# Masked source and target scores summed in PSUM in two slopes, VectorE keeping the larger of each pair

**Profile.** One profiled execution on the slowest core, in us unless ns is written; L12 is line 12 of the kernel. 1 busy time (PEld: TensorE's weight loads), 2 busy tenths in 40 slices (PEclk: granted clock), 3 DMA queues, 4 the chain that ended last, 5 costly groups with the idle time before them and its releaser, 6 DMA issues. The chain is left out here.

```text
span 4400.1 us, 77111 instructions
## 1 busy us (share of the span) xinstructions
PE 3398.0 (77%) x17592; PEld 2285.8 (52%) x17593; DVE 2918.2 (66%) x5843; ACT 2058.8 (47%) x4324; POOL 1826.4 (42%) x2018
## 2 busy tenths in 40 slices
PE   7887303777887888777873588888888289999998
PEld 5666202555555555555542355555555156666666
DVE  5666833999999999999985576666666233333333
ACT  3332614788878877777872122232322023333333
POOL 0000044777776767677772243443433112222222
PEclk8888555999999999999997789898989589999999
DMA  2221213444444544444576112121220432222221
GB/s 66 63 67 55 90 59 87 119 123 122 121 126 121 124 118 122 118 121 121 126 112 154 45 38 63 38 67 48 53 59 26 157 107 32 33 33 34 34 32 28
DMA packets 383506, 358.70 MB, mean 82 GB/s; under 512 B 169267, under 2 KB 342965, under 8 KB 382948
## 3 DMA queue, kind: packets, MB, share of 16 engines
q1 hardware_dynamic: 297524, 178.07, 16.1%
q0 software_dynamic: 68944, 161.55, 15.5%
q10 hardware_dynamic: 16704, 15.45, 1.3%
HBM read 281.34 MB, written 73.61 MB: 81 GB/s over the span
## 5 line engine op out<-in xcount | busy, mean ns | idle before, releaser
L746 POOL DMA_INDIRECT g_got<-t_table,g_idx x896 | 1007.4, 1124 | 266.9 <-issue 246.5
L890 PE MATMUL g_acc_ps<-g_got,g_sel 128*128 128x260 f32 x1792 | 476.1, 412 | 181.8 <-DVE g_got L1335 135.3
L1278 DVE TENSOR_TENSOR_SCAN m_h<-m_decay,m_state,m_drive 128x448 f32<-128x448 f32 x448 | 502.7, 1163 | 10.4 <-issue 3.5
L890 PEld LDWEIGHTS g_acc_ps<-g_got,g_sel 128*128 128x128 f32 x1792 | 355.7, 203 | 295.1 <-issue 224.6
L2361 PE MATMUL e_h_ps<-e_w,e_xT 128*128 x848 | 401.8, 597 | 29.8 <-SPq L2311 29.8
L2384 PE MATMUL e_y_ps<-e_w,e_hT 128*128 x1696 | 383.8, 379 | 0.8 <-DVE e_y L2502 0.8
L829 PE MATMUL m_y_ps<-m_hc,m_ident 128*128 128x448 f32 x896 | 381.7, 548 | 1.0 <-DVE m_hc L1286 1.0
L2384 PEld LDWEIGHTS e_y_ps<-e_w,e_hT 128*128 128x128 f32 x1696 | 314.0, 190 | 39.7 <-issue 1.4
L199 POOL DMA_INDIRECT t_xs<-r_xrows,r_rank_i x49 | 47.7, 974 | 604.4 <-DVE r_rank_i L489 589.8
L1025 ACT ACTIVATE m_decay<-m_dt,m_a_neg 128x448 f32<-128x448 f32 x448 | 273.3, 659 | 48.2 <-DMA g_target<-in_targets 16.2
L2331 POOL COPY e_at<-e_who 128x1 int32 (+1 forms) x106 | 19.2, 181 | 666.4 <-ACT e_wy L2434 661.8
(11 more groups left out here) (419 smaller groups left out, 7201.8 us busy)
## 6 DMA issues: line engine op xcount, KB each, us to landing
g_target<-in_targets SPq DMA_DIRECT2D x448, 128.0 KB
e_w<-in_ffn_W SPq DMA_DIRECT2D x16, 1024.0 KB, 10.8
g_got<-t_table,g_idx POOLq DMA_INDIRECT x896
e_rows<-t_xd ACTq DMA_DIRECT2D x106, 130.0 KB, 2.1
g_idx<-in_edges SPq DMA_DIRECT2D x448, 2.0 KB
t_table<-p_tab SPq DMA_DIRECT2D x14, 462.0 KB, 4.5
p_x<-in_xT SPq DMA_DIRECT2D x14, 448.0 KB, 5.2
t_xnT<-p_xn SPq DMA_DIRECT2D x14, 448.0 KB, 2.7
```

The source lines that it names most:

```text
L746: nc.gpsimd.indirect_dma_start(out=got[:, q, m, :], out_offset=None, in_=t["table"], in_offset=bass.IndirectOffsetOnAxis(ap=idx[:, q, m, 0 ...
L890: last = nc.tensor.matmul(acc_ps[:, b, 0:D + HEADS], sel[:, s % 2, b * PAIR + m, :], got[:, q, b * PAIR + m, 0:D + HEADS], start=(m == 0), ...
L1278: nc.vector.tensor_tensor_scan(h_t[:, k, :], decay[s % 2][:, k, :], drive[:, k, :], state[:, k, s:s + 1], ALU.mult, ALU.add).then_inc(scan ...
```

**Starting point.**

| | before |
|---|---|
| time, median of 3 runs | 4398.98 us (4398.97 to 4408.35) |
| profiled execution, its own time | 4402.53 us |
| its span | 4400.1 us |
| joined stage, from its first score matmul to its last logits | 735.6 to 2345.0 us |
| VectorE busy, 1100 to 2200 us | 1033.52 us |
| TensorE busy, 1100 to 2200 us | 890.54 us |
| ScalarE busy, 1100 to 2200 us | 862.94 us |
| GpSimd busy, 1100 to 2200 us | 781.45 us |
| fp32 weight load before the sum by target (L890) | 203 ns, 1792 records for 896 matmuls |

**Computes.**

```python
proj = (x @ gat_w.T).reshape(n, NH, FOUT)
s_src = jnp.sum(proj * gat_a_src, -1)
s_tgt = jnp.sum(proj * gat_a_tgt, -1)
e = jax.nn.leaky_relu(s_src[src] + s_tgt[tgt], 0.2)
exp_e = jnp.exp(e - jnp.max(e))
denom = jax.ops.segment_sum(exp_e, tgt, num_segments=n)
attn = exp_e / (denom[tgt] + 1e-16)
agg = jax.ops.segment_sum(proj[src] * attn[:, :, None], tgt, num_segments=n)
...
_, y = lax.scan(step, jnp.zeros((xc.shape[1], D_STATE), xs.dtype), (dA, dBx, Cm))
```

**Change tried.** The code table on chip gets four layers instead of three, and eight columns instead of five: for each head the target score (slope 1) and a fifth of it (slope 0.2), in three bf16 parts, and a layer ahead of them that holds 2^100 in all columns. TensorE first writes -2^100 into the bank by a product of ones, adds the four layers through the one-hot (an edge of the tile gets its 2^100 back), and then adds the gathered source scores by two fp32 matmuls, with the identity and with a fifth of it. VectorE takes the larger of the two slopes of each head by one reduce, at the start of its step; the score sum, the leaky step and the masking go. TensorE waits for the gather of quad s + 2 in step s, where VectorE waited for that of quad s + 1.

```diff
-CODE = HEADS + 1
+SLOPES = 2
+CODE = HEADS * SLOPES
+LAYERS = PARTS + 1
 BIG = 2.0 ** 100
...
-        code = sb(nc, ctx, "g_code", [P, NT, PARTS, CODE], BF16)
-        left = sb(nc, ctx, "g_left", [P, NT, HEADS])
+        code = sb(nc, ctx, "g_code", [P, NT, LAYERS, CODE], BF16)
+        left = sb(nc, ctx, "g_left", [P, NT, CODE])
+        fifth = sb(nc, ctx, "g_fifth", [P, P])
+        ones_h = sb(nc, ctx, "g_ones_h", [1, P], BF16)
+        minus_big = sb(nc, ctx, "g_minus_big", [1, QUAD * CODE], BF16)
...
-            nc.gpsimd.memset(code[:], 0.0).then_inc(pool_set, 1)
-            pool.wait_ge(pool_set, START + 1)
-            nc.gpsimd.memset(code[:, :, 0, HEADS:], BIG).then_inc(pool_set, 1)
+            nc.gpsimd.memset(code[:, :, 0, :], BIG).then_inc(pool_set, 1)
+            nc.gpsimd.memset(ones_h[:], 1.0).then_inc(pool_set, 1)
+            nc.gpsimd.memset(minus_big[:], -BIG).then_inc(pool_set, 1)
             nc.gpsimd.memset(emax[:], -BIG).then_inc(zeroed, 1)
...
+                q, n = slot_use(g, s)
                 pe.wait_ge(selT_ok, START + quad_no(g, s) + 1)
-                pe.wait_ge(gz_ok, START + quad_no(g, s))
                 pe.wait_ge(logit_ok, START + quad_no(g, s))
+                nc.tensor.matmul(st_ps[:, 0:QUAD * CODE], ones_h[:], minus_big[:], start=True, stop=False)
                 for m in range(QUAD):
-                    for n in range(PARTS):
-                        last = nc.tensor.matmul(st_ps[:, m * CODE:(m + 1) * CODE], selT[:, s % 2, m * P:(m + 1) * P],
-                                                code[:, bass.ds(tiles[m // PAIR], 1), n, :].rearrange("p i c -> p (i c)"),
-                                                start=(n == 0), stop=(n == PARTS - 1))
+                    for k in range(LAYERS):
+                        nc.tensor.matmul(st_ps[:, m * CODE:(m + 1) * CODE], selT[:, s % 2, m * P:(m + 1) * P],
+                                         code[:, bass.ds(tiles[m // PAIR], 1), k, :].rearrange("p i c -> p (i c)"), start=False, stop=False)
+                pe.wait_ge(got_in[q], 16 * QUAD * (n + 1))
+                slopes = st_ps[:, 0:QUAD * CODE].rearrange("p (m h l) -> p m h l", m=QUAD, h=HEADS)
+                nc.tensor.matmul(slopes[:, :, :, 0], ident[:], got[:, q, :, D:D + HEADS], start=False, stop=False)
+                last = nc.tensor.matmul(slopes[:, :, :, 1], fifth[:], got[:, q, :, D:D + HEADS], start=False, stop=True)
                 last.then_inc(st_mm, 1)
...
             target_scores(0, 0)
             turn_one_hot(0, 0, (nabs_ok, START + 2))
+            turn_one_hot(0, 1, None)
             target_scores(0, 1)
-            turn_one_hot(0, 1, None)
...
+                slopes = left[:].rearrange("p i (h l) -> p i h l", h=HEADS)
+                nc.vector.tensor_scalar(slopes[:, :, :, 0], score[:, :, HEADS:], 1.0, None, ALU.mult).then_inc(code_ok, 1)
+                nc.vector.tensor_scalar(slopes[:, :, :, 1], score[:, :, HEADS:], 0.2, None, ALU.mult).then_inc(code_ok, 1)
+                dve.wait_ge(code_ok, START + 5)
                 for n in range(PARTS):
-                    nc.vector.tensor_copy(code[:, :, n, 0:HEADS], piece).then_inc(code_ok, 1)
-                    dve.wait_ge(code_ok, START + 4 + 2 * n)
+                    nc.vector.tensor_copy(code[:, :, n + 1, :], left[:]).then_inc(code_ok, 1)
+                    dve.wait_ge(code_ok, START + 6 + 2 * n)
                     if n < PARTS - 1:
-                        nc.vector.tensor_tensor(left[:], piece, code[:, :, n, 0:HEADS], ALU.subtract).then_inc(code_ok, 1)
-                        dve.wait_ge(code_ok, START + 5 + 2 * n)
-                        piece = left[:]
+                        nc.vector.tensor_tensor(left[:], left[:], code[:, :, n + 1, :], ALU.subtract).then_inc(code_ok, 1)
+                        dve.wait_ge(code_ok, START + 7 + 2 * n)
...
-            st = st_ps[:, 0:QUAD * CODE].rearrange("p (j c) -> p j c", c=CODE)
-
-            def score_sum(g, s):
+            def logits(g, s):
                 if not there(g, s):
                     return
                 q, n = slot_use(g, s)
                 dve.wait_ge(st_mm, START + quad_no(g, s) + 1)
-                dve.wait_ge(got_in[q], 16 * QUAD * (n + 1))
-                if there(g, s - 1):
-                    dve.wait_ge(lr_ok, START + quad_no(g, s - 1) + 1)
-                    dve.wait_ge(logit_ok, START + quad_no(g, s - 1) + 1)
-                nc.vector.tensor_tensor(z[:], got[:, q, :, D:D + HEADS], st[:, :, 0:HEADS], ALU.add).then_inc(gz_ok, 1)
-
-            def leaky(g, s):
-                if not there(g, s):
-                    return
-                dve.wait_ge(gz_ok, START + quad_no(g, s) + 1)
-                nc.vector.scalar_tensor_tensor(lr[:], z[:], 0.2, z[:], ALU.mult, ALU.max).then_inc(lr_ok, 1)
-
-            def logits(g, s):
-                if not there(g, s):
-                    return
-                q, n = slot_use(g, s)
-                dve.wait_ge(lr_ok, START + quad_no(g, s) + 1)
                 if there(g, s - RING):
                     dve.wait_ge(exp_ok, START + quad_no(g, s - RING) + 1)
                 dve.wait_ge(emax_ok, START + n)
-                nc.vector.scalar_tensor_tensor(logit[:, q].rearrange("p (m h) -> p m h", m=QUAD),
-                                               st[:, :, HEADS:].to_broadcast([P, QUAD, HEADS]), BIG, lr[:],
-                                               ALU.subtract, ALU.add).then_inc(logit_ok, 1)
+                nc.vector.tensor_reduce(logit[:, q], st_ps[:, 0:QUAD * CODE].rearrange("p (n l) -> p n l", l=SLOPES), AX.X, ALU.max).then_inc(logit_ok, 1)
...
                     ahead = after(g, s + 1)
-                    score_sum(*ahead)
+                    logits(*ahead)
                     weigh(g, s)
-                    leaky(*ahead)
                     drives(g, s)
-                    logits(*ahead)
                     scan(g, s, 0)
                     scan(g, s, 1)
...
+            nc.vector.tensor_scalar(fifth[:], ident[:], 0.2, None, ALU.mult).then_inc(skip_ok, 1)
```

More of the change, by code:

```diff
@@ L583, in stage_both @@
         selT = sb(nc, ctx, "g_selT", [P, 2, QUAD * P], BF16)
-        z = sb(nc, ctx, "g_z", [P, QUAD, HEADS])
-        lr = sb(nc, ctx, "g_lr", [P, QUAD, HEADS])
         logit = sb(nc, ctx, "g_logit", [P, RING, QUAD * HEADS])
@@ L617, in stage_both @@
         target_in = sems(nc, ctx, "g", "target_in0 target_in1")
-        sel_ok, away_ok, selT_ok, turn_mm, st_mm, gz_ok, lr_ok, logit_ok, emax_ok, exp_ok, weighed, weighed_act = sems(
-            nc, ctx, "g", "sel_ok away_ok selT_ok turn_mm st_mm gz_ok lr_ok logit_ok emax_ok exp_ok weighed weighed_act")
+        sel_ok, away_ok, selT_ok, turn_mm, st_mm, logit_ok, emax_ok, exp_ok, weighed, weighed_act = sems(
+            nc, ctx, "g", "sel_ok away_ok selT_ok turn_mm st_mm logit_ok emax_ok exp_ok weighed weighed_act")
         acc_mm, acc_ok = (sems(nc, ctx, "g", f"{n}0 {n}1") for n in ("acc_mm", "acc_ok"))
@@ L936, in _ @@
             pe.wait_ge(pick_ok, START + 1)
-            pe.wait_ge(skip_ok, START + 3)
+            pe.wait_ge(skip_ok, START + 4)
             pe.wait_ge(dve_set, START + TABLES + 8)
-            pe.wait_ge(code_ok, START + 8)
+            pe.wait_ge(code_ok, START + 10)
             target_scores(0, 0)
             turn_one_hot(0, 0, (nabs_ok, START + 2))
+            turn_one_hot(0, 1, None)
             target_scores(0, 1)
-            turn_one_hot(0, 1, None)
             spread_b(0, 0, 0)
@@ L1226, in codes @@
             def codes():
-                dve.wait_ge(pool_set, START + 2)
-                piece = score[:, :, HEADS:]
+                dve.wait_ge(pool_set, START + 3)
+                slopes = left[:].rearrange("p i (h l) -> p i h l", h=HEADS)
+                nc.vector.tensor_scalar(slopes[:, :, :, 0], score[:, :, HEADS:], 1.0, None, ALU.mult).then_inc(code_ok, 1)
+                nc.vector.tensor_scalar(slopes[:, :, :, 1], score[:, :, HEADS:], 0.2, None, ALU.mult).then_inc(code_ok, 1)
+                dve.wait_ge(code_ok, START + 5)
                 for n in range(PARTS):
-                    nc.vector.tensor_copy(code[:, :, n, 0:HEADS], piece).then_inc(code_ok, 1)
-                    dve.wait_ge(code_ok, START + 4 + 2 * n)
+                    nc.vector.tensor_copy(code[:, :, n + 1, :], left[:]).then_inc(code_ok, 1)
+                    dve.wait_ge(code_ok, START + 6 + 2 * n)
                     if n < PARTS - 1:
-                        nc.vector.tensor_tensor(left[:], piece, code[:, :, n, 0:HEADS], ALU.subtract).then_inc(code_ok, 1)
-                        dve.wait_ge(code_ok, START + 5 + 2 * n)
-                        piece = left[:]
+                        nc.vector.tensor_tensor(left[:], left[:], code[:, :, n + 1, :], ALU.subtract).then_inc(code_ok, 1)
+                        dve.wait_ge(code_ok, START + 7 + 2 * n)
             def convolve(g, k):
@@ L1387, in _ @@
             dve.wait_ge(zeroed, START + 3)
-            score_sum(0, 0)
```

(1 more changed line is left out.)

**Forecast.** VectorE was taken to pace most steps, TensorE and ScalarE those projecting the next chunk. Some 6 of 16 steps save 1 us a chunk, less 0.5 us: 7 us over 14 chunks, less 2 us set-up, 4394 us; range 4358 to 4430.

**After the run.** Run time went up by 1.1%.

| | before | after |
|---|---|---|
| time, median | 4398.98 us | 4448.78 us (4445.90 to 4456.52) |
| ratio to before | | 1.0113, interval 1.0096 to 1.0130 |
| profiled execution, its own time | 4402.53 us | 4456.52 us |
| its span | 4400.1 us | 4454.8 us |
| VectorE busy, 1100 to 2200 us | 1033.52 us | 972.28 us |

The kernel became slower by 1.1%. All of it lies in the joined stage: from the first to the last drive product there it takes 1653.5 us (748.75 to 2402.22) instead of 1597.9 us (751.91 to 2349.85), 55.5 us more, and the spans of the two profiled executions differ by 54.7 us. (The profiled execution of the changed kernel is its longest of four; the medians differ by 49.8 us.)

The account below looks back on a forecast made before the run.

Parts of the forecast that it names:

- VectorE is busy for 94% and paces most steps: Joined stage, 1100 to 2200 us: VectorE sets the pace, except in steps projecting the next chunk, paced by TensorE and ScalarE.
- The saving is 0.17 us a step, 38 us in all: Joined stage: three small VectorE operations become one, saving 0.17 us a step, 38 us if every step gave it.
- TensorE's addition is 0.65 to 1.05 us a step: Joined stage: five bf16 matmuls, 0.24 us, and two fp32 ones with four loads of 0.1 to 0.2 us each.
- It hides where TensorE waits 1.41 us for ScalarE: Steps also projecting the next chunk: TensorE's added 0.65 to 1.05 us hides in its wait, but VectorE's saving is lost.
- The late gather costs 0.5 us a chunk: Once a chunk TensorE stands some 3 us for the gather; VectorE waits another 0.5 us for the matmuls behind it.
- The set-up gets about 2 us longer: Set-up: about 2 us longer, taken off the expected gain.
- The strongest way to slower, 4434 us: fp32 loads take 0.2 us each, the late gather's stand isn't caught up: 2.5 us lost a chunk; slower overall, chance 0.27.

**Why the prediction was wrong.**

The main cause: TensorE's part of a step grew by 0.77 us (2.06 to 2.83 us from the sum by target to the one-hot turn), and in the kernel before TensorE had no such time to spare at the chunk's edge and in the steps after it. With that additional work alone, read by nobody, the kernel before took 4443.49 us, 1.0116 times the time before, as much as the whole loss (1.0113). With TensorE's wait for the gather alone it took 1.0025 times, and with VectorE's saving alone 1.0003 times, no difference. The parts don't simply add up (50 and 11 us against a loss of 50 us), and with the additional work alone the loss lies in other steps than in the changed kernel, so that the two totals agree so closely is in part chance.

- *VectorE is busy for 94% and paces most steps.* This failed. Taking 38 us of work from VectorE, with TensorE as before, gave nothing: VectorE stood 38 us more, for ScalarE's exponential (28.4 to 39.3 us), for the sums by target (15.4 to 19.9 us) and ahead of its first operation of a step (34.5 to 43.8 us), and in smaller waits. Over a chunk the others, and not VectorE's own work, set the pace, although it was busy for 94%.
- *The saving is 0.17 us a step, 38 us in all.* As busy time the size was right: with one operation in the place of three it was 38 us; in the changed kernel, whose reduce takes 0.187 us where the score sum took 0.163 us, 24 us. As time of a step it was about half: step 1 of a chunk, which kept its saving, took 6.00 us before, 5.91 us with the saving alone and 5.93 us in the changed kernel (in most chunks), and later waits of the chunk took that back.
- *TensorE's addition is 0.65 to 1.05 us a step.* It measured 0.77 us, within the range. The five bf16 matmuls took 0.32 us instead of the 0.24 us reckoned (0.21 us of it from the one with a weight of one row), the two fp32 ones 0.45 us, 0.11 us for each of their four loads, near the low end of the 0.1 to 0.2 us allowed. The Trainium skill (TensorE: Matmul & The Clock Gate, Weight-path perf modes) says that the fast weight load is not used for fp32. The trace agrees: an fp32 load of 128 columns takes 189 to 203 ns on the mean of its line, a bf16 one through the one-hot 96 ns; they overlap in part, so that a load costs less than its length.
- *It hides where TensorE waits 1.41 us for ScalarE.* This is the step of the sum that failed. The addition was put at nothing in all 16 steps, with a reason that holds only for those in which TensorE waits so (steps 3 to 11, which also project the next chunk: they lost 1.0 us together in a chunk, for an addition of nine times 0.77 us); the steps without that wait were not costed. At the end of a chunk VectorE can't go on before TensorE's last sum over states, which stands behind the target scores in TensorE's order. That wait went from 6.8 to 21.0 us, step 0 from 7.76 to 8.70 us. The waits for the sums by target went from 15.4 to 40.4 us, in steps 2 and 3 above all; those of step 2 (12.2 us) fell in 7 chunks alone, behind a lower clock (below).
- *The late gather costs 0.5 us a chunk.* TensorE's stand was as said ("some 3 us": 1.8 to 3.3 us in all but one chunk). Its cost was small, as said, but more: the wait on TensorE alone, added to the kernel before, cost 11 us (1.0025, 1.0014 to 1.0037), 0.8 us a chunk.
- *The set-up gets about 2 us longer.* Not seen: the first drive product of the joined stage came 3.2 us earlier than before (748.75 against 751.91 us), and no run sized the set-up by itself.
- *The strongest way to slower, 4434 us.* It named the fp32 loads and the gather, and the measured time lies beyond it. Without the two fp32 matmuls and the wait the changed kernel took 4410.93 us, against 4440.56 us with the matmuls and without the wait: 30 of the 45 us that the latter lay above the kernel before (4395.56 us beside it). So the fp32 half of it was the larger part, though a load cost 0.11 us and not the 0.2 us named there; the chance and the range gave it too little.

A part of the loss is TensorE's clock, and a part is there at full clock. In two chunks steps 15 and 0 ran at full clock both before and after, and step 0 took 7.3 and 7.1 us before, 8.1 and 8.0 us after, which is the 0.77 us. One of them, before and then after (stretch, us, busy time and instructions of TensorE, its weight loads, VectorE, ScalarE and GpSimd, granted clock as a share of 2.4 GHz, DMA share, GB/s):

```profile
862.81:870.13 7.32, 5.09 (x30) 3.18 (x30) 7.06 (x12) 4.58 (x12) 5.78 (x7) 1.00 0.53 130
860.19:868.28 8.09, 5.79 (x39) 3.86 (x39) 6.93 (x10) 4.70 (x13) 6.41 (x8) 1.00 0.52 125
```

The loss of step 2 goes with the clock. In 7 of the 13 later chunks of the changed kernel step 2 was longer by 2.0 us, some 14 of the 55 us by which the joined stage grew, and in all 7 TensorE had run step 1 at a granted clock of 0.57 to 0.63. One such chunk (columns as before):

```profile
1107.00:1114.00 7.00, 4.81 (x26) 2.70 (x25) 5.04 (x6) 4.49 (x11) 4.00 (x5) 0.87 0.49 115
1114.00:1121.00 7.00, 7.00 (x34) 4.88 (x32) 6.13 (x10) 0.91 (x3) 4.66 (x5) 0.64 0.31 76
1121.00:1128.00 7.00, 6.77 (x48) 4.74 (x47) 5.73 (x8) 4.90 (x14) 2.58 (x3) 1.00 0.27 64
```

```profile
1108.84 1.09 DVE L1302 TENSOR_TENSOR m_yg<-m_y_ps,m_zs 128x896 f32<-128x896 f32 x1 [1.99 <-PE m_y_ps L832]
...
1110.99 2.63 PE L897 MATMUL g_acc_ps<-g_got,g_sel 128*128 128x260 f32 x8 [2.19 <-issue]
...
1115.74 3.19 PE L832 MATMUL m_y_ps<-m_hc,m_ident 128*128 128x448 f32 x4
...
1121.99 0.43 DVE L1331 TENSOR_TENSOR g_agg<-g_agg,g_acc_ps 128x260 f32 x1 [1.75 <-PE g_acc_ps L897]
```

TensorE idles 2.19 us while VectorE does the gated product and weighs the features, works on at 0.64 of full speed (the sum over states takes 3.19 us instead of 1.67), and VectorE then waits 1.75 us for a sum by target. The Trainium skill (TensorE: Matmul & The Clock Gate, What's actually happening) says that the slow clock is the default and activity releases it; the fall behind idling here agrees. In the kernel before the same gap was there (2.17 us), and the step behind it ran at 0.72 or 0.73 in 4 of 13 chunks and at full clock in the others. With the wait for the gather taken off TensorE and the fp32 matmuls kept, step 1 ran at 0.57 to 0.63 in 5 of 13 chunks, and step 2 took 8.3 us in just these; without the fp32 matmuls step 1 never ran below 0.71 and step 2 took at most 6.2 us. So in these executions the lower clock came with the fp32 matmuls; why, and what the added work would cost with the clock full throughout, no run shows.

With the added work alone and VectorE as before, the loss fell into step 0 instead (10.04 us), and there, too, behind an idle stretch and a lower clock: step 15 ran at 0.50 to 0.65 in 12 of 13 chunks, and in the one at 0.78 step 0 took 7.57 us. The lower clock alone is not enough, for in the kernel before step 15 ran at 0.56 to 0.58 in three chunks and step 0 behind it took 6.9 to 7.2 us.

**What to carry to other kernels.**

A busy share of 94% did not make VectorE the bottleneck here, where several engines hand work around in every step: find out what a saving is worth by taking the work away and leaving the rest as it is. Moving work to an engine that waits has to be costed in the steps in which it does not wait, and behind an idle stretch at the lower clock. An operand that an engine makes "a step ahead" has only as much slack as that engine runs ahead, so moving a matmul back in that engine's order need not gain anything (here 4458.7 us with the two fp32 matmuls moved behind the sum over states, against 4448.78 us).

**What the runs showed of the hardware.**

- A bf16 matmul with a weight of one row began its load 0.34 us after the last load of the sum by target ended, in 171 of 183 steps at full clock of the changed kernel and in 173 of 190 of the one with TensorE's work alone; in the kernel before, the bf16 load through the one-hot followed after 0.03 us in 114 of 195 (1507.71 to 1507.74). The matmuls behind it began 0.21 us later.
- Two fp32 matmuls of 16 columns, with a weight of 128 columns each, took 0.45 us of TensorE's order at full clock; four more bf16 matmuls through the one-hot took 0.11 us.
- TensorE's granted clock was 0.50 of full speed, 1.2 GHz, in 1445 to 1451 us of the run with TensorE's work alone, right behind 4.34 us of idling. In the changed kernel it was 0.57 to 0.63 of full speed over step 1, a mean of the two levels, behind 2.1 to 2.2 us of idling in 7 of 13 chunks.
